# Idle products and the order of the first two pairs between routing and experts

### Which function is being tuned?

```python
logits = (xt @ Wr + br) / TEMP
probs = jax.nn.softmax(logits, axis=-1)
w, idx = jax.lax.top_k(probs, TOP_K)                 # TOP_K = 2
w = w / jnp.clip(jnp.sum(w, axis=-1, keepdims=True), 1e-09)
comb = comb.at[jnp.arange(T)[:, None], idx].add(w)
h = jax.nn.gelu(jnp.einsum('td,edh->teh', xt, W1) + b1, approximate=False)   # 128 -> 256
o = jnp.einsum('teh,eho->teo', h, W2) + b2                                   # 256 -> 128
y = xt + jnp.einsum('teo,te->to', o, comb)
```

### What does the change do?

The idle products move from the start of the expert stage, where they stood behind the waits for the banks, the weights and the table, to just behind the plan's two turns; there are 24 of them instead of 18. They wait for the last copies out of the bank that they write. TensorE and ScalarE take both tiles of the first pair ahead of the second pair's. VectorE scales the first two pairs' outputs one step earlier than before.

```diff
--- before.py
+++ after.py
@@ -902,7 +902,7 @@
 BLANKS = 3
 N_BLANK = TOKENS // (BLANK * P) + 1
 IDLE_AT_PLAN = 10
-IDLE_TURNS = 18
+IDLE_TURNS = 24
 PARTED = 2
 EXPERT = HID + 2 + 2 * D
 EXPERT_ROW = EXPERT + D // 2
@@ -1556,6 +1556,10 @@
             pe.wait_ge(x2_s.sem, x2_s.at(B - 1))
             for i in range(2):
                 pe.transpose(p_h[0:1, i * TILES:(i + 1) * TILES], here[0:TILES, i:i + 1], ident[0:TILES, 0:TILES]).then_inc(table_p.sem, 1)
+            pe.wait_ge(x4T_s.sem, x4T_s.at(B - 1))
+            pe.wait_ge(onT3_s.sem, onT3_s.at(B - 1))
+            for _ in range(IDLE_TURNS):
+                pe.matmul(p_tb[:, 0:P], ident[:, :], ident[:, :], start=True, stop=True)
             then["pe"](pe)
 
 
@@ -1694,12 +1698,13 @@
                     done = dve.tensor_tensor(own[r][:, h, :].bitcast(I32), theirs, theirs, ALU.bitwise_and)
                 done.then_inc(w_s.sem, 2)
 
+            for j, q, _ in behind(i, k, r, 3):
+                for h in range(2) if parted(j) else ():
+                    dve.wait_ge(y_p.sem, y_p.at(j, h + 1))
+                    dve.tensor_scalar(y[q][:, h, :], p_y[2 * j + h][:, 0:D], rows[q][:, h, D:D + 1], None, ALU.mult).then_inc(y_s.sem, 1)
+
             for j, q, kq in behind(i, k, r, 4):
-
                 if parted(j):
-                    for h in range(2):
-                        dve.wait_ge(y_p.sem, y_p.at(j, h + 1))
-                        dve.tensor_scalar(y[q][:, h, :], p_y[2 * j + h][:, 0:D], rows[q][:, h, D:D + 1], None, ALU.mult).then_inc(y_s.sem, 1)
                     continue
                 n = tiles_of(j)
                 dve.wait_ge(y_p.sem, y_p.at(j))
@@ -1770,10 +1775,10 @@
                     copied(0, 0, 0, 0)
                     copied(0, 0, 0, 1)
                     gelued(0, 0, 0)
+                    gelued(0, 0, 1)
                     copied(1, 0, 1, 0)
-                    gelued(0, 0, 1)
+                    gelued(1, 1, 0)
                     copied(1, 0, 1, 1)
-                    gelued(1, 1, 0)
             elif isinstance(i, int) and i == PARTED:
                 turned(i, k, r)
                 gelued(1, 1, 1)
@@ -1787,8 +1792,6 @@
         before["pe"](pe)
         pe.wait_ge(w["loaded3"].sem, w["loaded3"].at(0))
         pe.wait_ge(table.sem, 1)
-        for _ in range(IDLE_TURNS):
-            pe.matmul(p_x[1][:, 0:P], ident[:, :], ident[:, :], start=True, stop=True)
 
         def banks_of(waits, i):
 
@@ -1870,12 +1873,12 @@
                 turn_first(0, 0)
                 turn_first(0, 1)
                 hidden_first(0, 0)
+                hidden_first(0, 1)
+                outputs_first(0, 0)
                 turn_first(1, 0)
-                hidden_first(0, 1)
+                outputs_first(0, 1)
+                hidden_first(1, 0)
                 turn_first(1, 1)
-                outputs_first(0, 0)
-                hidden_first(1, 0)
-                outputs_first(0, 1)
                 hidden_first(1, 1)
             elif i == 2:
                 turn(i, k, r)
```

### What did one profiled run look like?

The page is one execution under the profiler, slowest core; times in us unless marked ns, Lnnn a source line. Parts: engine busy times, 40 slices in busy tenths (PEclk is TensorE's granted clock), DMA queues, the critical chain, the costliest instruction groups (busy, mean ns, idle before and its releaser), DMA issues. The chain is left out here.

```text
span 606.5 us, 14145 instructions
## 1 busy us (share of the span) xinstructions
PE 494.7 (82%) x4150; PEld 333.6 (55%) x4150; DVE 434.1 (72%) x1069; ACT 344.1 (57%) x733; POOL 369.5 (61%) x604
## 2 busy tenths in 40 slices
PE   5667899999999999998877888888657997887800
PEld 4523455555555555444464566665547987787800
DVE  5676878888888888772236899998758996565406
ACT  2016767777777777677525677776641665454500
POOL 3465677777777777533331177777663677777750
PEclk9759999999999999999999999998957999998955
DMA  3756535433433334400029999999712333333229
GB/s 104 171 149 185 121 98 125 108 99 91 98 107 94 104 110 109 108 4 5 1 87 365 380 371 366 368 368 367 155 41 54 96 90 88 82 88 88 65 79 348
DMA packets 78751, 90.01 MB, mean 148 GB/s; under 512 B 8395, under 2 KB 56032, under 8 KB 78688
## 3 DMA queue, kind: packets, MB, share of 16 engines
q1 hardware_dynamic: 72824, 79.67, 44.4%
q0 software_dynamic: 4576, 8.47, 4.2%
q10 hardware_dynamic: 1288, 1.11, 0.6%
HBM read 30.47 MB, written 59.72 MB: 149 GB/s over the span
## 5 line engine op out<-in xcount | busy, mean ns | idle before, releaser
L456 DVE TENSOR_REDUCE negmax<-p_dve 128x4 f32<-128x1024 f32 x128 | 156.3, 1224 | 48.3 <-PE p_dve L682 46.6
L574 ACT ACTIVATE probs<-p_exp 128x1024 f32<-128x1024 f32 x128 | 130.8, 1022 | 29.6 <-PE p_exp L656 28.8
L1641 POOL DMA_INDIRECT back<-XN2T,rows x79 | 90.0, 1139 | 34.5 <-issue 19.2
L1114 POOL DMA_INDIRECT disp<-pay,pos x64 | 68.1, 1064 | 28.8 <-issue 20.4
L673 PE MATMUL p_out<-probs,V 128*32 128x256 f32 x1024 | 75.2, 388 | 0.0
L1694 DVE TENSOR_TENSOR own<-expert 128x578 int32 x79 | 56.5, 757 | 8.3 <-issue 8.3
L656 PE MATMUL p_exp<-QS,KS 64*128 64x256 bf16 x512 | 50.6, 276 | 11.2 <-ACT probs L574 5.9
L682 PE MATMUL p_dve<-KS,QS 61*128 61x256 bf16 x512 | 51.6, 282 | 9.3 <-DVE negmax L456 9.2
L1763 ACT ACTIVATE hid<-p_qkv,own 128x128 f32<-128x128 f32 x150 | 43.0, 370 | 16.1 <-PE p_qkv L1803 16.1
L1803 PE MATMUL p_qkv<-XN2T,own 128*128 128x128 f32 x316 | 43.3, 279 | 0.0
L1803 PEld LDWEIGHTS p_qkv<-XN2T,own 128*128 128x128 f32 x316 | 39.3, 195 | 0.7 <-ACT XN2T L1753 0.3
(11 more groups left out here) (272 smaller groups left out, 1200.3 us busy)
## 6 DMA issues: line engine op xcount, KB each, us to landing
disp<-fill SPq DMA_DIRECT2D x8, 4160.0 KB, 37.4
scratch<-part SPq DMA_DIRECT2D x32, 192.0 KB, 2.1
KS<-scratch SPq DMA_DIRECT2D x32, 192.0 KB, 3.2
QS<-scratch SPq DMA_DIRECT2D x32, 192.0 KB, 4.3
rows<-disp SPq DMA_DIRECT2D x79, 65.0 KB, 1.9
scratch<-part SPq DMA_DIRECT2D x32, 128.0 KB, 1.9
own<-back SPq DMA_DIRECT2D x8, 512.0 KB, 4.4
expert<-in_W_dram SPq DMA_DIRECT2D x1, 2064.0 KB, 8.9
```

Source lines behind the costliest of these rows:

```text
L456: dve.tensor_reduce(negmax[q][:, i, :, 2 * hp:2 * hp + 2], p_dve[buf][:, :].rearrange("p (v w k) -> p v w k", v=HALF, k=S), AX.X, ALU.max, ...
L574: act.activation(probs[s % 4][:, :, :, :].rearrange("p v w q -> p (v w q)"), p_exp[:, :], ACT.Exp)\
L1114: pool.indirect_dma_start(out=disp, out_offset=bass.IndirectOffsetOnAxis(ap=pos[q][:, i, k:k + 1], axis=0), in_=pay[q][:, k, i, :], in_off ...
L1641: pool.indirect_dma_start(out=back, out_offset=bass.IndirectOffsetOnAxis(ap=rows[r][:, h, D + 1:ROW].bitcast(U32), axis=0), in_=y[r][:, h, :],
```

### How long did it take before?

| what | before |
|---|---|
| median of 3 runs | 608.85 us |
| the profiled execution's own time | 608.46 us |
| its span | 606.5 us |
| mean granted TensorE clock | 0.928 |
| TensorE / VectorE / ScalarE / GpSimd busy | 82% / 72% / 57% / 61% |

### What did the forecast say?

The prediction took the first rows' landing after the payload scatter, not TensorE, to bound the expert stage's start. With the earlier outputs' gain swallowed, its terms summed to 0 to 0.5 us on 608.85: 608.6 us, range 606.0 to 610.9.

### Faster or slower?

The kernel now needs 0.77% more time.

The changed kernel takes 612.59 us (median of 23 runs, 608.84 to 616.10) against 607.29 us for the kernel before (median of 23 runs on the same chips): ratio 1.0077, 95% interval 1.0054 to 1.0100. It is slower by 0.8%, some 4.7 us by the ratio (the two medians lie 5.3 us apart). The profiled execution took 612.4 us, its span is 610.5 us, and the mean granted clock is 0.931 (0.928 before). Busy shares are 81% for TensorE, 71% for VectorE, 56% for ScalarE and 61% for GpSimd.

What follows compares the result with a forecast made beforehand.

Steps and rivals of the forecast that it cites:

- The idle products: Ahead of the first expert pairs: 48 passes end near 463.7 us, or 466.3; the start moves by less than 0.5 us.
- the strongest way to slower: Under the first pairs: 2.1 us idle ahead of the rows drops the clock, adding 1.8 us, 611 us in all.
- The earlier outputs: At the first expert pair: its outputs, moved ahead of the second pair's turn, and GpSimd's first scatter start about 1.1 us earlier.
- swallowed ahead of the fifth scatter: On GpSimd at 477.70 us: its 1.28 us standstill, waiting for VectorE's third pair, absorbs the gain of about 1.1 us.
- VectorE's later copies: On VectorE in the first pairs: waiting for both early outputs ahead of weight copies may delay later copies by about 0.5 us.
- a sum of 0 to 0.5 us: Over the whole kernel: both parts together come to 0 to 0.5 us on 608.85, no change that can be measured.

### Why was the prediction wrong?

The forecast was no change, 608.6 us; the changed kernel takes 612.59 us against 607.29, 0.8% slower.

**The main cause.** GpSimd falls into step with VectorE. Each scatter of the outputs starts 0.40 us after one of VectorE's weight copies starts, ends only 0.85 us after that copy ends, so it takes 1.88 us where an unhindered one takes 0.98, and the next one starts at the same place of VectorE's next round of 2.19 us. Seven scatters in a row go that way, against one before, and the twelfth starts 5.7 us later, counted from TensorE's first turn of the expert stage. The rows of later pairs are loaded only when such scatters have landed: between 476 and 494 us SyncE's queue waited 6.9 us for that instead of 3.6, and TensorE was busy 16.01 us instead of 18.00. What leads into it is VectorE's part of the change, the earlier scaling of the first outputs: undone alone in the changed kernel it gave 608.71 us (ratio 1.0006 to the kernel before), made alone on the kernel before 610.16 us (ratio 1.0050). With VectorE's scaling of the kept input replaced by a fill of nearly equal time (the kept input is then not scaled) no scatter took 1.85 us or more, and the changed kernel took 607.10 us, ratio 1.0005.

**The idle products: right in what mattered, in part by luck.** The prediction had them end near 463.7 at full clock, or 466.3 with the clock falling, with the start moved by under half a microsecond. They ended at 463.8 because two errors cancelled: they began 0.36 us sooner than forecast (458.24 against 458.6) and took 5.57 us instead of 5.1, 116 ns a pass at a granted clock of 1.00 and not 107. The 214 ns that the estimate halved came from products whose last ones ran at a higher clock (0.50 from 454 to 457 us, 0.68 from 457 to 458). TensorE then waited 1.41 us for the rows, where 2.1 was forecast. The start moved by 0.48 us, counted from the plan's turns (7.58 us before, 7.10 after). Moved alone they gave 607.75 us against 606.91 (ratio 1.0017, 0.9978 to 1.0057). The fall of the clock under the first pairs that the prediction named as the strongest way to slower did occur in the profiled execution of that run (0.50 from 472 to 475 us), but the last scatter came at 119.32 us after the first turn against 119.26. The way to slower was another.

**The earlier outputs: right.** TensorE's order was to bring the first outputs, and with them the first scatter, about 1.1 us forward; it was 1.12 us for the outputs and 1.31 us for the first scatter. That this is swallowed ahead of the fifth scatter was right too: the wait there grew from 1.28 to 2.16 us.

**The step that failed: VectorE's later copies, "about 0.5 us", and nothing behind them.** The prediction said that VectorE, waiting for the early outputs ahead of its weight copies, may push its later copies back by about 0.5 us, and closed with a sum of 0 to 0.5 us. The sum did not say which way it counted; 608.6 lies 0.25 below 608.85, as if it were a gain, although the only term sized there was this loss. Two waits were counted and only their length. VectorE takes instructions in order, so a wait ahead of a copy moves all that follows. Up to the third pair it waited 0.31, 0.64 and 1.56 us for outputs in the changed kernel (2.51 us), and 0.40, 0.67 and 0.23 us before (1.30 us). From the first turn, the fifth pair's copy came 1.5 us later (4.42 against 2.91), the sixth's 3.4 us (9.17 against 5.77), the eighth's 1.7 us (13.21 against 11.52). What that costs by itself is small as far as it was measured: with the fill in both kernels the change was behind by 0.86 us between the medians (607.10 and 606.24), and by 0.82 us at the last scatter of the two profiled executions.

**The term that was missing: how long a scatter takes beside VectorE.** The sum took GpSimd's scatters as given, and put their length at no change without a reason; eight took 1.88 or 1.89 us where one had. The trace of the kernel before had the warning: the fifth scatter of the kernel before took 1.88 us where others took 0.98. It too started 0.39 us after a copy. There VectorE had slack and waited for TensorE (0.23 us ahead of its output scaling at 476.45), the next copy came 2.47 us after the last instead of 2.19, and the next scatter started only 0.11 us after it and took 1.50 us; from then on GpSimd made three scatters in two rounds (1.26, 0.98 and 1.27 us plus three gaps of 0.30 make 4.41 us). The change took that slack away.

The Trainium skill, "SBUF — State Buffer", section "Who interferes with whom", says that a VectorE instruction in a two-port mode and GpSimd exclude each other for the whole instruction, and names `tensor_scalar` among those that can enter such a mode. The trace agrees in one direction and in part, if the scaling of the kept input, a `tensor_scalar` from SBUF to SBUF, ran in such a mode: in the rounds of the chain its second instruction ended 0.05 us after the scatter (480.75 against 480.70), and the two took 0.65 or 0.66 us instead of 0.60, but the first one ran in its usual 0.34 us inside the scatter. The other way round the scaling did not hold a scatter, as the last of the seven shows. The same section of the Trainium skill says that `tensor_tensor` with both inputs in SBUF contends with GpSimd's reads, and infers that it does not stall descriptor generation. The weight copies are such a `tensor_tensor`, and the scatter takes its offsets from SBUF. Here they do hold it: with the scalings over, a scatter of the kernel before that started 0.08 us after a copy took 1.52 us. That it is the reading of the offsets that is held is not shown.

What stays open: how a scaling that has ended decides whether a scatter is held by the first or by both instructions of the copy behind it; whether the part alone (0.5%) costs less than the whole change (0.8%), as the two intervals overlap; and where the loop behind makes up what was lost.

### What carries over to other kernels?

An instruction can take 0.98 or 1.88 us for the same work, by what another engine does beside it: look at the shortest and longest of one group, and at which instruction of the other engine the ends keep a fixed distance from. What stands beside a long one need not be what holds it: here the scaling ended with it, but the distance to the copy's end was the one that stayed. Where two engines run in rounds, add start, length and gap and take away the other's round; if the sum gives the start back, the slow case holds itself up, and a single delay need not end it. Here one extra fill on VectorE shifted the start from 0.40 to 0.18 us after the copy once, three scatters later it was 0.39 us again, and the kernel took 614.21 us, no less than the changed kernel. Moving an in-order engine's wait ahead of its bulk work costs slack; here a first scatter 1.3 us sooner was bought with some 5 us at the end.

### What did the runs show of the hardware that was not expected?

- The same scatter took 0.98 to 2.12 us. Of the 254 scatters longer than 1.03 us in the eight profiled executions, 253 ended 0.85 us (0.84 to 0.87) after the end of one of VectorE's weight copy instructions. A copy is two of them, 0.76 us each, the second starting 0.67 us after the first. A scatter held by the first ends 0.18 us after the whole copy, as with 1.20 us at 499.16 (copy at 498.75) in the kernel before; one held by the second ends 0.85 us after it, as with 1.88 us in the chain.
- Which of the two it is turned on a few hundredths of a microsecond: with a scaling directly ahead of the copy, starts of 0.32 to 0.38 us after it gave 1.23 to 1.29 us and starts of 0.39 to 0.41 us gave 1.88 us (25 of 25); without one, starts of 0.40 to 0.42 us gave 1.20 to 1.21 us (4 of 4). The start and the scaling do not explain every case: one start of 0.17 us gave 2.12 us, in the changed kernel with VectorE's part undone.
- The hold works both ways: the kept input's two scaling instructions took 0.60 us where no scatter ended under the second, 0.64 to 0.68 us where one did, and 0.78 and 0.81 us once each.
- With a wait of TensorE for the first rows of 1.36 to 1.46 us behind the idle products, the granted clock stayed full in three of the profiled executions and fell to 0.50 for some 3 us in two others (from 470 us with VectorE's part undone, from 472 us with the idle products alone).
- TensorE's first turn of the expert stage began anywhere between 464.9 and 469.3 us in the eight profiled executions, from stages that no edit touched. Single profiles are to be compared from that turn on.
